# A fused attention and low-rank feed-forward kernel: low-rank factors and first weight blocks loaded one per step, the tanh of the gates issued later

### Which function is being tuned?

```python
def _L0_xattn_ref(pcd_up, pcd_down, Wq, Wk, Wv, Wskip):
    q = jnp.einsum('oc,bcn->bon', Wq, pcd_up)
    k = jnp.einsum('oc,bcm->bom', Wk, pcd_down)
    v = jnp.einsum('oc,bcm->bom', Wv, pcd_down)
    energy = jnp.einsum('bcn,bcm->bnm', q, k) / scale
    attention = jax.nn.softmax(energy, axis=-1)
    x = jnp.einsum('bnm,bcm->bcn', attention, v)
    skip = jnp.einsum('oc,bcn->bon', Wskip, pcd_up)
    return skip + x

def _L0_ffn_ref(x, lora_A, lora_B, W, bias, lora_weights):
    h = jnp.einsum('bsd,nrd->nbsr', x, lora_A)
    lora_out = jnp.einsum('nbsr,nor->bso', h, lora_B * coef)
    return jnp.einsum('bsd,od->bso', x, W) + bias + lora_out

x = x + jnp.tanh(g_xattn[0]) * _L0_xattn_ref(_layernorm(x), ctx_1024, Wq, Wk, Wv, Wskip)
x = x + jnp.tanh(g_ffn[0]) * _L0_ffn_ref(_layernorm(x), lora_A, lora_B, W, bias, lora_weights)
```

### What was edited?

In the loop of the attention stage on SyncE, `lora_a` is no longer loaded in one go with the eight `coef` and eight `b_all` loads at step 7 of batch 12, but in two halves at step 7 of batches 4 and 5, and one `coef` and one `b_all` load at step 7 of each of batches 6 to 13. The first eight blocks of W are no longer loaded together at step 7 of batch 14, but one at every even step of batches 14 and 15; `a_half` stays at step 7 of batch 14. In the prologue ScalarE does the tanh of the gates after `ctx_high(0)` and the three copies to `wt`, where it stood in front of them. VectorE does `gv_low(0, 0)` before the last two `stats_of` and `gv_low(0, 1)` right after `aggregate(0)`, where both stood after `shift(0)`.

```diff
-                    def load_lora():
-                        sp.dma_start(a_nat[:, :], lora_a.rearrange("n r d -> (n r) d")).then_inc(s_lora_in, 16)
-                        for n in range(NADAPT):
-                            sp.dma_start(coef[n * RANK:(n + 1) * RANK, :],
-                                         lora_weights[n:n + 1].rearrange("(a n) -> a n", a=1).to_broadcast([RANK, 1])
-                                         ).then_inc(s_lora_in, 16)
-                        for n in range(NADAPT):
-                            sp.dma_start(b_all[:, :, n, :], lora_b[n].rearrange("(p t) r -> p t r", p=P)
-                                         ).then_inc(s_lora_in, 16)
-
-                    def load_ffn():
-                        load_a_half(sp, 0)
-                        for n in range(2):
-                            load_w_pair(sp, n)
+                    def load_lora_a(half):
+                        cols = slice(half * (D // 2), (half + 1) * (D // 2))
+                        sp.dma_start(a_nat[:, cols], lora_a.rearrange("n r d -> (n r) d")[:, cols]
+                                     ).then_inc(s_lora_in, 16)
+
+                    def load_lora_b(n):
+                        sp.dma_start(coef[n * RANK:(n + 1) * RANK, :],
+                                     lora_weights[n:n + 1].rearrange("(a n) -> a n", a=1).to_broadcast([RANK, 1])
+                                     ).then_inc(s_lora_in, 16)
+                        sp.dma_start(b_all[:, :, n, :], lora_b[n].rearrange("(p t) r -> p t r", p=P)
+                                     ).then_inc(s_lora_in, 16)
...
-                        if g == STEPS * (B - 4) + 7:
-                            load_lora()
-                        if g == STEPS * (B - 2) + 7:
-                            load_ffn()
+                        if b in (4, 5) and m == 7:
+                            load_lora_a(b - 4)
+                        if 6 <= b < 6 + NADAPT and m == 7:
+                            load_lora_b(b - 6)
+                        if b in (B - 2, B - 1) and m % 2 == 0:
+                            load_w_part(sp, b - B + 2, m // 2)
+                        if b == B - 2 and m == 7:
+                            load_a_half(sp, 0)
...
-                    act.wait_ge(s_gates_in, 32)
-                    nc.scalar.activation(tg[:, :], gates[:, :], ACT.Tanh).then_inc(s_tanh, 1)
                     ctx_high(0)
                     act.wait_ge(s_wsc, 4)
                     for i in range(3):
                         nc.scalar.activation(wt[:, i, 0, :, :].rearrange("p t c -> p (t c)"), ps_wt[i],
                                              ACT.Copy, scale=wscale[:, i:i + 1]).then_inc(s_wth, 1)
+                    act.wait_ge(s_gates_in, 32)
+                    nc.scalar.activation(tg[:, :], gates[:, :], ACT.Tanh).then_inc(s_tanh, 1)
...
-                    for i in range(2, STEPS):
+                    for i in range(2, STEPS - 2):
+                        stats_of(0, i)
+                    gv_low(0, 0)
+                    for i in range(STEPS - 2, STEPS):
                         stats_of(0, i)
                     aggregate(0)
+                    gv_low(0, 1)
...
                     shift(0)
-                    gv_low(0, 0)
-                    gv_low(0, 1)
```

More of the change, by code:

```diff
@@ L741, in _ @@
                             if m == 0:
-                                dve.wait_ge(s_lora_in, 16 * (1 + 2 * NADAPT))
+                                dve.wait_ge(s_lora_in, 16 * (2 + 2 * NADAPT))
                                 max_of_lora(0, a_nat[:, :])
@@ L801, in transpose_lora_b @@
                         if k == 0:
-                            pe.wait_ge(s_lora_in, 16 * (1 + 2 * NADAPT))
+                            pe.wait_ge(s_lora_in, 16 * (2 + 2 * NADAPT))
                         for t in range(4):
```

### What did one profiled run look like?

One profiled execution on the slowest core, in us unless ns is written; L12 is line 12 of the kernel. 1 busy time (PEld: TensorE's weight loads), 2 busy tenths in 40 slices (PEclk: granted clock), 3 DMA queues, 4 the chain that ended last, 5 costly groups with the idle time before them and its releaser, 6 DMA issues.

```text
span 2245.7 us, 28467 instructions
## 1 busy us (share of the span) xinstructions
PE 2182.8 (97%) x10208; PEld 1016.9 (45%) x10208; DVE 1525.2 (68%) x2701; ACT 903.2 (40%) x1589; POOL 971.6 (43%) x714
## 2 busy tenths in 40 slices
PE   5999999999999989889999999999999999999999
PEld 2444444444444444344444444444454444444444
DVE  6888888888888878677455454545566656565653
ACT  4767777777667757544111111111251111111110
POOL 1122222222222212136445454445478777677775
PEclk7999999999999999999999999999999999999999
DMA  5677777777777795856786767686748676766763
GB/s 161 158 178 170 175 177 174 173 176 176 178 174 174 190 180 138 183 154 175 214 203 186 205 191 201 184 221 168 230 153 225 182 222 164 218 177 206 196 191 99
DMA packets 624812, 409.77 MB, mean 182 GB/s; under 512 B 524832, under 2 KB 542240, under 8 KB 624416
## 3 DMA queue, kind: packets, MB, share of 16 engines
q1 hardware_dynamic: 620064, 391.18, 67.6%
q10 hardware_dynamic: 4608, 16.78, 2.9%
HBM read 181.41 MB, written 100.66 MB: 126 GB/s over the span
## 4 chain that ended last, share of the span: by engine, by line
PE 53%; DVE 1%; ACT 1%; issue 1%; DMA 0%; POOL 0%; POOLq 0%; DVEq 0%; ACTq 0%
PE ps_b L1366 5%; PE ps_b L1364 5%; PE ps_b L1365 5%; PE ps_a L1364 5%; PE ps_c L1366 5%; PE ps_c L1364 5%; PE ps_a L1366 5%; PE ps_c L1365 5%; PE ps_a L1365 5%; PE ps_d L1364 2%; PE ps_d L1366 2%; PE ps_d L1365 2%; DVE uc L1230 1%; PE ps_a L1341 0%; DMA xr<-in_L_ffn_W 0%
## 5 line engine op out<-in xcount | busy, mean ns | idle before, releaser
L1093 POOL TENSOR_TENSOR xr<-xr,run 128x512 f32<-128x512 f32 x256 | 354.3, 1394 | 318.6 <-DVE run L1285 239.0
L361 POOL TENSOR_TENSOR ul<-u,uh 128x512 f16<-128x512 f32 x128 | 157.6, 1235 | 643.3 <-ACT uh L424 543.9
L761 PE MATMUL ps_s<-pt,vh 128*128 128x512 f16 x1024 | 308.6, 383 | 19.0 <-issue 18.8
L1189 ACT ACTIVATE un<-u32n 128x512 f16<-128x512 f32 x192 | 115.4, 625 | 503.6 <-DVE u32n L1269 215.8
L1274 DVE TENSOR_TENSOR un<-u32n,un 128x512 f16<-128x512 f32 x192 | 247.0, 1304 | 39.4 <-ACT un L1189 35.2
L443 ACT ACTIVATE pf<-ps_e,nbias,e_scale 128x512 f32<-128x512 f32 x256 | 198.6, 776 | 140.1 <-DVE nbias L587 140.0
L1299 DVE SCALAR_TENSOR_TENSOR xr<-ps_b,a_ffn,xr 128x512 f32<-128x512 f32 x64 | 48.0, 750 | 281.4 <-PE ps_b L1366 264.6
L604 DVE SCALAR_TENSOR_TENSOR pn<-pf,rinv,pn 128x512 f16<-128x512 f32 x256 | 180.9, 748 | 76.1 <-ACT pn L453 72.1
L453 ACT ACTIVATE pn<-pf,rinv 128x512 f16<-128x512 f32 x256 | 170.8, 714 | 127.4 <-DVE rinv L598 109.5
L1195 ACT ACTIVATE run<-ps_a,a_ffn 128x512 f32<-128x512 f32 x64 | 43.7, 686 | 422.8 <-PE ps_a L1366 414.9
L761 PE MATMUL ps_e<-gh,uh 128*128 128x512 f16 x512 | 195.1, 381 | 6.3 <-POOL ul L361 6.3
(11 more groups left out here) (169 smaller groups left out, 4109.9 us busy)
## 6 DMA issues: line engine op xcount, KB each, us to landing
xb<-in_x SPq DMA_DIRECT2D x64, 512.0 KB, 5.5
x_scratch<-xb SPq DMA_DIRECT2D x64, 512.0 KB, 4.4
u32n<-x_scratch SPq DMA_DIRECT2D x32, 1024.0 KB, 7.2
xr<-x_scratch SPq DMA_DIRECT2D x64, 512.0 KB, 6.6
acc_scratch<-xr SPq DMA_DIRECT2D x64, 512.0 KB, 5.8
xr<-acc_scratch SPq DMA_DIRECT2D x64, 512.0 KB, 6.7
out<-xr SPq DMA_DIRECT2D x64, 512.0 KB, 4.9
wscan<-in_L_ffn_W ACTq DMA_DIRECT2D x32, 512.0 KB, 4.1
```

The costliest lines, as they stand in the source:

```text
L361: nc.gpsimd.tensor_tensor(ul[:, ct, cols], u32[:, ct, :], uh[:, ct, cols], ALU.subtract).then_inc(s_ul, 1)
L761: ins = nc.tensor.matmul(dst, lhs, rhs, start=first and n == 0, stop=last and n == len(ops) - 1)
L1093: nc.gpsimd.tensor_tensor(o, o, run[:, h, :], ALU.add).then_inc(s_add, 1)
L1189: nc.scalar.activation(un[:, SLOT[i], 0, :], operand(i), ACT.Copy).then_inc(s_uhi, 1)
```

### How fast was the old version?

| what | value |
|---|---|
| median of three runs | 2244.29 us |
| the profiled execution's own time | 2247.47 us |
| its span in the profile | 2245.7 us |
| TensorE (PE) busy | 2182.8 us, 97% of the span |
| VectorE (DVE) busy | 1525.2 us, 68% |
| PE busy in the 40 us from 0 | 19.79 us, granted clock 0.79 |
| PE busy in the 270 us from 130 | 269.03 us, granted clock 1.00, DMA share 0.75 |
| PE busy in the 20 us from 800 | 13.59 us, granted clock 0.83, DMA share 1.07 |
| PE busy in the 20 us from 920 | 11.04 us, granted clock 0.74, DMA share 1.00 |
| PE busy in the 400 us from 1100 | 400.00 us, granted clock 1.00 |

### Did it help?

The changed kernel took 2223.93 us (median of 5 runs, 2222.27 to 2226.64). The kernel before, measured again beside it, took 2247.75 us (median of 5, 2241.43 to 2249.7). The difference of the medians is 23.8 us. The ratio is 0.99 with a 95% interval of 0.9882 to 0.9918, so 18 to 27 us less. The forecast was 2221 us.

A forecast was written before the change was run, and what follows sets the result against it. The prediction took TensorE to bound the attention stage, busy 269.03 of 270 us. Bursts 16.6 + 3.7 = 20.3 us plus prologue 3.3 us made 23.6 us, so 2244.3 - 23.6 = 2220.7 us; it predicted 2221, range 2214 to 2231.

The forecast's parts named there:

- 16.6 us of idle time: Attention stage: TensorE waits 7.6 us after the low-rank loads and 9.0 us after the W blocks; both go.
- 3.7 us for matmuls at half the granted clock: Behind the two waits: slow matmuls worth 1.8 us after the low-rank loads and 1.9 us after W.
- TensorE can't catch up: Attention stage: TensorE, full everywhere else, cannot make up either burst's loss, so together 20.3 us reach the end.
- That term: SyncE's queue: a `b_all` load given out one per step holds it about 1.5 us (12.00 / 8).
- The step: Attention stage: 1.5 us per `b_all` load against steps of some 7 us and three steps' lag; transposes come in time.
- The rival: Transposes without slack: sixteen scattered loads cost 2.3 us each, 37 us, ending at 2258 us; slower by over 0.5%: chance 0.02.
- Its price for the clock: In the rival: about 0.8 us of low clock behind each scattered load's wait of 1.5 us.
- Forecast 3.3 us: Prologue: ending ScalarE's wait on the gates and making two `gv_low` earlier saves 3.3 us, less certain because of pipeline fill.
- 2.7 us forward: Prologue: taking out ScalarE's wait on the gates until 15.85 us brings the weights about 2.7 us forward.
- The forecast of 23.6 us: Whole kernel: 20.3 us from the two bursts plus 3.3 us from the prologue, giving 2220.7 us.
- the order in the queue: SyncE's queue: eight `b_all` issues held it 12.00 us while a transpose stood behind them, so TensorE starved.

### Why was the prediction right?

**The main cause.** Two bursts of loads stood in the same DMA queue of SyncE as the transposes of the softmax weights, and TensorE, which is otherwise full, ran dry behind each: 7.6 us idle after the low-rank loads and 9.0 us after the first blocks of W. Giving out the first alone took 9.7 us off the time (2235.4 against 2245.1 us), giving out the second alone took 10.9 us (2234.2 us). The new order in the prologue alone took 4.1 us (2240.95 us). The three add up to 24.8 us, against 23.8 us for the whole change. The burst of W in the kernel before, in SyncE's queue and then on TensorE:

```profile
903.13 8.66 SPq L121 DMA_DIRECT2D xr<-in_L_ffn_W  x8
911.89 8.98 SPq L282 DMA_TRANSPOSE pt<-pn  x1
```

```profile
916.81 0.59 PE L761 MATMUL ps_s<-pt,vh 128*128 128x512 f16 x2
...
919.40 0.60 PE L804 MATMUL ps_g<-ident,b_all 128*128 128x128 f32 x4
...
932.84 1.01 PE L761 MATMUL ps_s<-pt,vh 128*128 128x512 f16 x2 [8.96 <-issue]
...
937.34 0.60 PE L804 MATMUL ps_g<-ident,b_all 128*128 128x128 f32 x4
```

**Idle time and the clock behind it.** The prediction took 16.6 us of idle time and added 3.7 us for matmuls at half the granted clock behind each wait, 20.3 us in all. The rows above give the clock's price directly: the twelve matmuls of a step's product with V took 919.40 - 916.81 = 2.6 us ahead of the wait and 937.34 - 932.84 = 4.5 us behind it, 1.9 us more. Behind the low-rank burst they took 4.6 us (806.41 to 810.98 us), 2.0 us more. So the clock cost 3.9 us, close to the 3.7 us of the prediction. The granted clock there was 0.50, the lower of TensorE's two levels (1.2 GHz where full is 2.4), after a stretch without matmuls. The times agree with waits and clock together (9.7 + 10.9 = 20.6 us for the two bursts), but each has an interval of some 3 us to either side, so that they alone could not tell 20.3 from 16.6 us.

**TensorE can't catch up.** The argument was that a stage in which TensorE is busy for 269 of 270 us gives every lost microsecond to the end. The attention stage now ends 23.4 us earlier and the kernel 23.6 us earlier in the profile. Of these, 3.8 us are there at the first product with the transposed weights and 19.6 us come behind it, against 3.3 and 20.3 us forecast.

**The scattered loads cost almost nothing.** The prediction rated each `b_all` load at 1.5 us of queue time (12.00 / 8). That term was too large: alone, one holds the queue for 0.58 us, and 1.5 us is the mean in a row of eight only. The step stood because it erred on the safe side. The rival, sixteen small waits with slow matmuls behind each and a time of 2258 us, did not occur: with the low-rank loads alone given out, no wait on the transposes appears in batches 6 to 13, and with one block of W at every even step the longest is 0.8 us, where the kernel before waited 0.3 us. Its price for the clock, 0.8 us behind a wait of 1.5 us, stood on no row. With W's blocks in two groups of four, the matmuls behind a wait of 1.3 us ran at full clock, while behind one of 2.7 us, with W's burst on GpSimd, the slow clock cost 1.7 us.

**The prologue.** Forecast 3.3 us, measured 4.1 us with that part alone (interval 1.6 to 5.6). The weights of the projections (`wt`) were to come 2.7 us forward, and TensorE's first matmul with them does (16.45 against 19.13 us). The first product with the transposed softmax weights comes 3.6 us earlier, and nothing of that is lost in the fill behind it. How much of it is the tanh and how much the two earlier `gv_low` was not tried apart.

**What was luck.** The forecast of 23.6 us meets the measured 23.8 us more closely than the interval (18 to 27 us) can show. The waits themselves vary from one kernel to the next by up to 1.6 us with the same burst in place (7.6 to 8.1 us behind the low-rank loads, 7.8 to 9.4 us behind W).

**What was left unsaid.** The prediction spoke only of the order in the queue. With the burst of W moved to GpSimd's queue the wait fell from 9.0 to 2.7 us, not to nothing; so some 6 us of it were the order in the queue. The rest goes with full DMA engines: a store of x held SyncE for 10.11 us at a DMA share of 1.03 to 1.16, and the transposes stood behind it. That the full engines were what held the store was not tested by itself. For the low-rank burst the same move put another wait in the place of the first (15.2 us for GpSimd's `ul`, 9.5 us more in all), so its split between queue order and full engines stays open.

### What carries over to other kernels?

Where one queue issues both prefetches that have time and transfers that a full engine needs in each step, look for the places where the engine's few long waits fall right behind a row of prefetch issues; spread the prefetches over steps with spare DMA share, no finer than the slack asks (four blocks of 512 KB in a step made one wait of 1.3 us here, one every other step lengthened one from 0.3 to 0.8 us, and the times agree within 0.1%). Count the slow clock behind each wait as part of its price: in this kernel 2 us behind waits of 7.6 and 9.0 us, 1.7 us behind one of 2.7 us, nothing behind one of 1.3 us. Be wary of moving such a burst to an engine that also makes operands: it helped with 4.5 MB in nine loads (7.2 us less) and hurt with the low-rank loads, seventeen of them and `b_all` in 64-byte pieces (9.5 us more). Which of these differences did it was not tried.

### What did the hardware show that I had not expected?

- The time to issue a load is not a property of the load: one `b_all` took 0.58 us on SyncE, eight in a row 12.00 us. A store that mostly takes about 1 us to issue took 10.11 us while another queue's burst was on the engines.
- The slow clock costs nearly as much behind a short wait as behind a long one: 1.7 us after 2.7 us without matmuls, 1.9 us after 9.0 us. After 1.3 us it cost nothing.
- GpSimd's own issues stall too: seven `b_all` loads went out in 8.08 us, the eighth only after another 9.80 us, with no work of any other engine given as the cause.
